# Attention's end, the middle stage and the last stage put in another order: turns ahead of waits, maxima between gate products, roots by ScalarE, four query banks

## The chip, the cores and the metric

The kernel runs on the 8 cores of one Trainium2 chip. Each core runs the same program on its own 4 of the 32 sequences; the cores do not talk to each other. The time is that of the slowest core, in microseconds of the device, median of several executions. A profile holds the engines of one execution: PE (TensorE), DVE (VectorE), ACT (ScalarE), POOL (GpSimd) and SP (SyncE), with the clock that was granted to PE as a share of its full speed.

## What is computed

Two transformer layers on x of 32 × 64 × 256, each a cross-attention and a feed-forward block, with quantised weights and activations:

```python
    x = x + _L0_xattn_ref(_layernorm(x), ctx, ...)   # 16 heads of 16, int8-like q, k, v and weights over 2048 keys
    x = x + _L0_ffn_ref(_layernorm(x), w1, g1, w2, g2, w3, g3)
    x = x + _L1_xattn_ref(_layernorm(x), ctx, itok, ...)   # latent keys, rope, window of 8, 16 heads of 128
    x = x + _L1_ffn_ref(_layernorm(x), w_gate_up, w_proj)

    # _L0_ffn_ref: every linear layer rounds its rows to 127 steps of their largest element
    swish = jax.nn.silu(_linear_bit(x, w1, g1))
    h = swish * _linear_bit(x, w2, g2)
    return _linear_bit(h, w3, g3)

    # _L1_ffn_ref: weights are rounded to -1, 0, 1 in groups of 64, times the group's mean size
    gate, up = jnp.split(jnp.einsum('bsd,hd->bsh', x, ternary_quant(w_gate_up)), 2, axis=-1)
    return jnp.einsum('bsh,dh->bsd', rms_norm(jax.nn.silu(gate) * up), ternary_quant(w_proj))
```

## The kernel before

Each core holds its 256 rows as two tiles of 128 (t = 0, 1), and weights with the contracted dimension on the 128 partitions. The program is a row of stages. In each, every engine has its own list of instructions, written out by hand; engines wait for each other by semaphores only (`wait_ge`), and a list is worked off strictly in order, so whatever stands behind a waiting instruction waits too. A stage ends for all engines when the last one is through. Three stages are touched.

**Attention of layer 0** (`l0_attention`). 32 turns n (16 heads × 2 tiles). Per turn: PE scores 2048 keys in two halves (L1024), DVE scales each half and takes the row's extreme (L1077), a bias follows (L1082), ACT takes the exponential to bytes (L1106), PE turns the bytes in pairs as 16-bit words (L1034), ACT or DVE (`by_vec`) copies the words out of PSUM (L1000, L998), POOL spreads them to bf16 (L1145), and PE weighs the values (L1048). At the end the last turn's words go past POOL, by DVE (L1097) and ACT (L1119). PE also spreads the latent keys of layer 1 there (`prepare.spread`, L848 and L852), DVE rotates them (L876, L878). `keep_warm` issues products whose results nobody reads (L949).

**Middle stage** (`l0_project_ffn`). Projection of the attention (`attended`, L1325), the norm, gates and ups per (tile, half) n = 0 to 3 (`gate_up`, L1463; ACT's Silu L1257; DVE's product L1360), POOL's gain (L1410), DVE's largest element (L1367), steps (L1370), rounded rows (L1375 to L1378), turns (L1486), the last product (L1494), the next norm, and the compressed queries qc (L1513 to L1399). Beside it, the stage prepares layer 1: it folds weights (L887, L901, L928, copied out by `move_queries`, `move_folded`, `move_keys`), and POOL rounds the weights of layer 1's feed-forward in six pieces, called groups n = 0 to 5 of 1024 columns, in place in `g_w`. A group needs its sums (DVE, `group_sums`, L668) and scales (DVE, `group_scales`, L678 to L680), then on POOL a product with the inverse scale (L688), the ternary pair (L689, L690), a product with the scale (L697), and the detour of two sums (L710, L711). PE turns a finished group (`turn_groups`, L726) and ACT copies it out (`move_groups`, L734, L737).

**Last stage** (`l1_attention_ffn`). Queries in eight rotations, 4 heads × one tile each (`rotate`, L1792), each into one PSUM bank, multiplied by the table on DVE (`rope`, L1656); latent scores (L1798) and rotary scores (L1805) per sequence b = 0 to 3; softmax on DVE and ACT (`shift`, `divide`), turns (L1817), weighing (L1823), projection (L1828), the norm, three bf16 parts of the normed rows (`cut`, `rest_of`, `low` L1711), gates and ups (L1847), turns (L1859), last products (L1866), and the output. POOL rounds groups 2 to 5 meanwhile.

What orders the work around the change: in the middle stage POOL takes groups 0 and 1 (up to the ternary pair), then the four gains, then waits for the rounded rows (`h16_ready`), finishes group 1 and takes group 2 up to its ternary pair. In the last stage the second tile's rotations share two banks, by

```python
                need(pe, rope_ready, n - 1)
```

so rotation n waits for the DVE product of rotation n − 2.

## Time and profile before

| | us |
|---|---|
| median of 3 runs (lowest, highest) | 265.69 (264.36, 267.39) |
| profiled execution | 264.83 |
| its spans, 8 cores | 260.8 to 263.0 (cores 3 and 6: 263.0) |
| busy on core 6: PE, DVE, ACT, POOL | 203.1, 212.0, 175.5, 164.6 |

The profiled execution's time is a little longer than the longest span, since it holds what lies before the first and after the last instruction. The busy times are sums over all stages and say little on any one of them; the rows further down are from the timeline of single stretches. A row of the timeline gives the start from the span's beginning, the busy time, the engine, the line, the operation, what it writes and reads, how many instructions were merged, and in brackets the engine's idle time ahead of it with what ended that.

### The profile page before, as it was taken

What the parts mean: (1) busy time and instruction counts of PE and PEld (TensorE: products, weight loads), DVE (VectorE), ACT (ScalarE), POOL (GpSimd) and SP (SyncE); (2) the same over time, 40 slices, a digit from 0 to 9 for tenths busy, and PEclk for the clock granted to TensorE, in tenths of its full rate; (3) what the DMA queues carried; (4) which work ended last, traced back from release to release, by engine and by line L of the source; (5) the groups of instructions that cost most, each with busy time, mean ns of one, the idle gap of its engine ahead of it and who ended that gap; (6) DMA issues with size and microseconds to landing.
All of it is one profiled execution on the core that took longest, in us unless ns stands there. A gap on an engine that the chain in (4) does not pass through costs nothing. (4 is left out here: it accounts for less than half of the span.)

```text
span 263.0 us, 4864 instructions; the slowest of 8 cores (260.8 to 263.0 us)
## 1 busy us (share of the span) xinstructions
PE 203.1 (77%) x1845; PEld 134.6 (51%) x1865; DVE 212.0 (81%) x455; ACT 175.5 (67%) x214; POOL 164.6 (63%) x116
## 2 busy tenths in 40 slices
PE   4589999847576786776859668768688979997885
PEld 3466666537134444443436346524458737763474
DVE  1748588896998999999999996679985967848655
ACT  3316878897798999999998995489682003473320
POOL 8003563630535888788898676997498959997000
PEclk9999999997995899999997989979997977999999
DMA  3999300000699991000000000200000000000001
GB/s 72 299 245 313 111 1 0 2 0 2 104 155 258 227 325 43 0 2 0 2 0 2 4 1 16 66 0 2 0 1 2 2 0 0 0 2 0 0 2 40
DMA packets 9908, 15.15 MB, mean 58 GB/s; under 512 B 1341, under 2 KB 7549, under 8 KB 9662
## 3 DMA queue, kind: packets, MB, share of 16 engines
q1 hardware_dynamic: 7550, 13.28, 18.0%
q0 software_dynamic: 2336, 1.57, 4.8%
q8 instruction: 15, 0.25, 0.4%
q14 instruction: 7, 0.06, 0.1%
HBM read 16.16 MB, written 0.26 MB: 62 GB/s over the span
## 5 line engine op out<-in xcount | busy, mean ns | idle before, releaser
L1077 DVE TENSOR_SCALAR_CACHE_REDUCE neg_scores<-ps_s,neg_q_step 128x1024 f32<-128x1024 f32 x64 | 80.2, 1279 | 3.4 <-PE ps_s L1024 3.4
L1145 POOL TENSOR_SCALAR probsT<-words 128x2048 bf16<-128x2048 uint8 x31 | 58.5, 1897 | 21.6 <-ACT words L1000 13.3
L1106 ACT ACTIVATE probs<-neg_scores,exp_bias 128x2048 uint8<-128x2048 f32 x32 | 63.8, 1996 | 2.5 <-DVE exp_bias L1082 2.5
L1024 PE MATMUL ps_s<-kT,qT 128*128 128x512 bf16 x114 | 34.9, 405 | 9.0 <-DVE neg_scores L1077 5.9
L1034 PE MATMUL ps_w<-ident,probs 128*128 128x128 bf16 x244 | 20.0, 228 | 15.1 <-DVE words L998 9.4
L1034 PEld LDWEIGHTS ps_w<-ident,probs 128*128 128x128 bf16 x244 | 15.8, 103 | 28.4 <-issue 25.6
L538 POOL TENSOR_TENSOR rest<-kf,parts 128x1024 f32<-128x1024 f32 x4 | 8.5, 2128 | 24.2 <-ACT parts L454 24.2
L1000 ACT ACTIVATE words<-ps_w 128x1024 uint16<-128x1024 uint16 x20 | 20.3, 1016 | 3.4 <-PE ps_w L1034 3.4
L354 PE MATMUL ps_k<-w_qkv,condT 128*128 128x256 f32 x64 | 18.9, 431 | 4.6 <-DMA condT<-in_condT 4.3
L1048 PE MATMUL ps_o<-v_int,probsT 128*128 128x16 bf16 x512 | 17.7, 171 | 4.2 <-POOL probsT L1145 2.3
L1024 PEld LDWEIGHTS ps_s<-kT,qT 128*128 128x128 bf16 x128 | 9.2, 99 | 22.0 <-DVE neg_scores L1077 16.4
L1048 PEld LDWEIGHTS ps_o<-v_int,probsT 128*128 128x128 bf16 x512 | 16.3, 98 | 4.8 <-POOL probsT L1145 2.6
L354 PEld LDWEIGHTS ps_k<-w_qkv,condT 128*128 128x128 f32 x64 | 12.5, 216 | 9.1 <-issue 6.8
L697 POOL TENSOR_TENSOR g_hat<-g_hat,g_scale 128x1024 bf16<-128x1024 bf16 x6 | 11.4, 1895 | 5.2 <-DVE f_h L1378 4.4
L385 PE MATMUL ps_v<-condT,w_qkv 128*128 128x512 f32 x32 | 14.5, 595 | 0.0
L688 POOL TENSOR_TENSOR g_hat<-g_w,g_inv 128x1024 bf16<-128x1024 bf16 x6 | 11.4, 1900 | 2.8 <-POOLq L1015 2.4
L710 POOL TENSOR_TENSOR g_hat<-g_hat,g_w 128x1024 bf16<-128x1024 bf16 x6 | 12.8, 2133 | 0.4
L711 POOL TENSOR_TENSOR g_w<-g_w,g_hat 128x1024 bf16<-128x1024 bf16 x6 | 12.7, 2118 | 0.5
L406 PE MATMUL ps_t<-ident,parts 128*128 128x128 bf16 x128 | 9.1, 231 | 4.2 <-DVE kT L590 2.6
L540 POOL TENSOR_TENSOR parts<-rest,parts 128x1024 bf16<-128x1024 f32 x4 | 8.5, 2130 | 5.3 <-ACT parts L458 5.3
L573 DVE TENSOR_REDUCE ps_small<-ps_k 128x64 f32<-128x1024 f32 x4 | 4.9, 1229 | 8.1 <-PE ps_k L341 8.1
L406 PEld LDWEIGHTS ps_t<-ident,parts 128*128 128x128 bf16 x128 | 8.1, 103 | 5.7 <-DVE kT L590 3.0
(323 smaller groups left out, 477.6 us busy)
## 6 DMA issues: line engine op xcount, KB each, us to landing
w_o<-in_W_oH SPq DMA_DIRECT2D x1, 2048.0 KB, 24.1
condT<-in_condT SPq DMA_DIRECT2D x3, 512.0 KB, 8.6
w<-in_L_ffn_w1T SPq DMA_DIRECT2D x1, 1024.0 KB, 13.5
w<-in_L_ffn_w2T SPq DMA_DIRECT2D x1, 1024.0 KB, 15.6
w<-in_L_ffn_w3T SPq DMA_DIRECT2D x1, 1024.0 KB, 18.2
g_w<-in_L_ffn_w_gate_up POOLq DMA_DIRECT2D x1, 1024.0 KB, 15.6
uqT<-in_W_uqT SPq DMA_DIRECT2D x1, 768.0 KB, 11.8
wqr<-in_W_qr_twice SPq DMA_DIRECT2D x1, 768.0 KB, 20.5
```

Source lines behind the costliest of these rows:

```text
L354: pe.matmul(ps_k[:, i, :], condT[:, b, tok], w[:, b, D:2 * D], start=(b == 0), stop=False)
L385: last = pe.matmul(ps_v[n % 2][:], w[:, b, 2 * D + c * P:2 * D + (c + 1) * P], condT[:, b, j * 512:(j + 1) * 512], start=(b == 0), stop=(b ...
L406: last = pe.transpose(ps_t[i % TURNED][:, a, :], rows[:, a, :], k.ident16[:])
L710: link(pool.tensor_tensor(hat, hat, w, ALU.subtract))
L711: pool.tensor_tensor(w, w, hat, ALU.add).then_inc(k.g_made, 1)
L1000: eng.activation(to, source, ACT.Copy).then_inc(words_by_act, 1)
L1024: last = pe.matmul(ps_s[m % SLOTS][:, j * 512:(j + 1) * 512], k.qT[:, t, h % 2, h // 2, :], k.kT[:, h // 2, cols], start=True, stop=True)
L1034: last = pe.transpose(to, rows[:, b * P:(b + 1) * P], k.ident16[:])
L1048: last = pe.matmul(k.ps_o[:, n * HD0:(n + 1) * HD0], probsT[:, n % BUFS, b, r, :], k.v_int[:, b, r, h * HD0:(h + 1) * HD0], start=(b + r = ...
L1077: vec.tensor_scalar(neg[:, n % NEGS, c * HALF:(c + 1) * HALF], ps_s[m % SLOTS][:], k.neg_q_step[:, t, h:h + 1], None, ALU.mult, ALU.min, a ...
L1106: act.activation(probs[:, n % BUFS, :], neg[:, n % NEGS, :], ACT.Exp, bias=bias[:, n % BUFS:n % BUFS + 1], scale=-1.0, accum_out=k.expsum[ ...
L1145: pool.tensor_scalar(probsT[:, n % BUFS], flat(words[:, n % WORD_BUFS]).bitcast(U8).rearrange("p (b n r) -> p b r n", r=2, n=P), 1.0, 0.0, ...
```

## The change

In **attention's end** word copies of turn 28 go from ACT to DVE, between the last two halves to be scaled. PE's wait for all scaled halves moves behind turn 29. The spread of the latent keys moves from behind turn 31 to ahead of the weighing that follows turn 30. One of two group sums goes behind the last word copy, the other and the scales go to the middle stage.

In the **middle stage** the scales of group 0, the sums and scales of group 1 stand behind the attention rows on DVE. DVE takes the largest elements between the gate products. POOL takes gains 0 and 1 ahead of group 1's ternary pair and leaves group 2's ternary pair to the last stage. PE gets seven more products that keep it busy. DVE copies the turned rows ahead of two small operations. The next norm's root is taken by ACT (Sqrt), with one correcting step on DVE in place of three iterations, and the copies of folded keys and of group 0 go behind that.

In the **last stage** the second tile's rotations have four banks and no wait, the scores wait per four heads, and the turns of groups 4 and 5 go to another bank and ahead of other work.

```diff
     def by_vec(n):
-        return n % BY_VEC == BY_VEC - 1 or n >= N0 - 3
+        return n % BY_VEC == BY_VEC - 1 or n >= N0 - 4
...
             for n in range(N0 + 5):
-                if n == N0:
-
-                    pe.wait_ge(scaled, 2 * N0)
                 if n < N0:
                     score(n, 0)
                     score(n, 1)
                 if 3 <= n < N0 + 3:
                     turn(n - 3)
+                if n == N0:
+                    pe.wait_ge(scaled, 2 * N0)
+                if n == N0 + 1:
+                    prepare.spread(pe)
                 if n >= 5:
                     weigh(n - 5)
...
-                if n == N0 + 2:
-                    prepare.spread(pe)
...
-                if n in (N0 + 1, N0 + 2):
-                    group_sums(k, vec, n - N0 - 1, n - N0)
-                if n >= 4 and by_vec(n - 4):
+                if n >= 4 and by_vec(n - 4) and n != N0:
                     move_words(vec, n - 4)
...
+                if n == N0 - 1:
+                    move_words(vec, N0 - 4)
                 if n < N0:
                     scale(n, 1)
+            group_sums(k, vec, 0, 1)
             wait_last(vec)
             vec.tensor_copy(*last_spread(0)).then_inc(last_probsT, 1)
-            group_scales(k, vec, 0, 2)
             prepare.rotate_keys(vec)
...
-            move_groups(k, act, 0, ps_g[0])
             for t in range(NT):
                 centre(t)
+            act.wait_ge(var2_ready, 1)
+            for t in range(NT):
+                act.activation(root2[:, t:t + 1], k.norm2["var"][:, t:t + 1], ACT.Sqrt).then_inc(root2_ready, 1)
             act.wait_ge(xc_turned, 1)
             act.activation(xcT[:], ps_xc, ACT.Copy).then_inc(xcT_ready, 1)
+            move_groups(k, act, 0, ps_g[0])
...
+            group_scales(k, vec, 0, 1)
+            group_sums(k, vec, 1, 2, to=ps_sums1)
+            group_scales(k, vec, 1, 2, sums=ps_sums1)
...
+            gate(0)
+            gate(1)
+            group_sums(k, vec, 2, 3, to=ps_sums)
+            group_scales(k, vec, 2, 3, sums=ps_sums)
+            largest_half(0)
+            gate(2)
+            largest_half(1)
+            gate(3)
+            largest_half(2)
+            link(vec.tensor_scalar(hmax[:, cols[0]], hmax2[:, 0, 0:1], hmax2[:, 0, 1:2], None, ALU.max))
+            largest_half(3)
+            link(vec.tensor_scalar(hmax[:, cols[1]], hmax2[:, 1, 0:1], hmax2[:, 1, 1:2], None, ALU.max))
...
+            vec.wait_ge(h_turned, 1)
+            vec.tensor_copy(hT[:, 0], ps_hT[0]).then_inc(hT_by_vec, 1)
             link(*[vec.reciprocal(hover[:, c], hfloor[:, c]) for c in cols])
...
-            layernorm_scale(k, vec, k.norm2, shift=False)
...
+            move_keys_by_vec(k, vec, 1, ps_kk[KEYS_TO[1]])
...
+            vec.wait_ge(root2_ready, NT)
+            link(*[vec.reciprocal(k.rstd[:, c], root2[:, c]) for c in cols])
+            link(*[vec.tensor_scalar(k.norm2["tmp"][:, c], k.rstd[:, c], k.rstd[:, c], half_var[:, c], ALU.mult, ALU.mult) for c in cols])
+            link(*[vec.tensor_scalar(k.rstd[:, c], k.norm2["tmp"][:, c], 1.5, k.rstd[:, c], ALU.add, ALU.mult) for c in cols])
...
+            pe.wait_ge(k.vo_moved, 1)
+            keep_warm(pe, ps_h[2][:, 0], k.ident16[:], k.tern[:, 0, 0:512], 4)
             turn_rows(1)
+            keep_warm(pe, ps_h[2][:, 0], k.ident16[:], k.tern[:, 0, 0:512], 3)
...
-            pe.wait_ge(k.kk_by_vec, 1)
-            turn_groups(k, pe, 0, ps_g[0])
...
+            pe.wait_ge(k.kk_by_vec, 1)
+            turn_groups(k, pe, 0, ps_g[0])
             turn_groups(k, pe, 1, ps_g[1])
...
-            for banks in ((flat(ps_q[0][:]), flat(ps_q[1][:])), (flat(ps_q[2][:]), flat(ps_x[:])))]
+            for banks in ((flat(ps_q[0][:]), flat(ps_q[1][:])), (flat(ps_q[2][:]), flat(ps_x[:]), ps_p0[:], ps_o0[:]))]
...
-                need(pe, rope_ready, n - 1)
+                if t == 0:
+                    need(pe, rope_ready, n - 1)
...
-                pe.wait_ge(rope_ready, G * (b // 2 + 1))
                 for h in range(H1):
+                    if h % 4 == 0:
+                        pe.wait_ge(rope_ready, G * (b // 2) + h // 4 + 1)
...
-                if n % 2:
-                    pe.wait_ge(k.g_moved, NR - 2 + (n + 1) // 2)
...
+            turn_groups(k, pe, 4, ps_g4[2])
             turn_h(0)
             gate_up(2)
-            turn_groups(k, pe, 4, ps_g4[1])
             turn_h(1)
+            pe.wait_ge(k.g_moved, NR - 1)
+            turn_groups(k, pe, 5, ps_g4[2])
             gate_up(3)
-            pe.wait_ge(hT_ready, 2)
-            turn_groups(k, pe, 5, ps_g4[1])
             turn_h(2)
```

PE at attention's end before, from turn 30 on (ps_s and ident,probs: a turn; probsT: a weighing; kvT: the spread):

```order
L1034 MATMUL ps_s<-ident,probs 128x128 x8
L1048 MATMUL ps_o<-v_int,probsT 128x16 x16
L949 MATMUL ps_s<-kT,ident 128x512
L1034 MATMUL ps_w<-ident,probs 128x128 x4
L1034 MATMUL ps_s<-ident,probs 128x128 x4
L1048 MATMUL ps_o<-v_int,probsT 128x16 x16
L949 MATMUL ps_s<-kT,ident 128x512 x2
L848 MATMUL ps_s<-kvT,w_kr 128x256 x2
L852 MATMUL ps_s<-ident,kvT 64x64 x8
L1048 MATMUL ps_o<-v_int,probsT 128x16 x32
```

The same place now:

```order
L1040 MATMUL ps_s<-ident,probs 128x128 x8
L854 MATMUL ps_s<-kvT,w_kr 128x256 x2
L858 MATMUL ps_s<-ident,kvT 64x64 x8
L1054 MATMUL ps_o<-v_int,probsT 128x16 x16
L1040 MATMUL ps_w<-ident,probs 128x128 x4
L1040 MATMUL ps_s<-ident,probs 128x128 x4
L1054 MATMUL ps_o<-v_int,probsT 128x16 x16
L955 MATMUL ps_s<-kT,ident 128x512 x2
L1054 MATMUL ps_o<-v_int,probsT 128x16 x32
```

The two rows of the spread stand ahead of turn 31 (four turns into ps_w and four into ps_s) and no longer between it and the last weighings.

POOL in the middle stage before, from group 1's first product on (g_hat and g_q: a group's work; f_hg: the gains):

```order
L688 TENSOR_TENSOR g_hat<-g_w,g_inv 128x1024
L689 TENSOR_SCALAR g_q<-g_hat 128x1024
L690 TENSOR_SCALAR g_hat<-g_q 128x1024
L1410 TENSOR_TENSOR f_hg<-f_h,gain 128x512 x4
L697 TENSOR_TENSOR g_hat<-g_hat,g_scale 128x1024
L710 TENSOR_TENSOR g_hat<-g_hat,g_w 128x1024
L711 TENSOR_TENSOR g_w<-g_w,g_hat 128x1024
L688 TENSOR_TENSOR g_hat<-g_w,g_inv 128x1024
L689 TENSOR_SCALAR g_q<-g_hat 128x1024
L690 TENSOR_SCALAR g_hat<-g_q 128x1024
```

The same place now:

```order
L687 TENSOR_TENSOR g_hat<-g_w,g_inv 128x1024
L1443 TENSOR_TENSOR f_hg<-f_h,gain 128x512 x2
L694 TENSOR_SCALAR g_q<-g_hat 128x1024
L695 TENSOR_SCALAR g_hat<-g_q 128x1024
L1443 TENSOR_TENSOR f_hg<-f_h,gain 128x512 x2
L702 TENSOR_TENSOR g_hat<-g_hat,g_scale 128x1024
L716 TENSOR_TENSOR g_hat<-g_hat,g_w 128x1024
L717 TENSOR_TENSOR g_w<-g_w,g_hat 128x1024
L687 TENSOR_TENSOR g_hat<-g_w,g_inv 128x1024
```

The ternary pair of group 1 stands between the gains; that of group 2 has left the stage.

PE in the last stage before, from the second tile's rotations on (ps_aq2, ps_ax: the banks they write):

```order
L1792 MATMUL ps_aq2<-qc,wqr 128x128 x4
L1792 MATMUL ps_ax<-qc,wqr 128x128 x4
L1792 MATMUL ps_aq2<-qc,wqr 128x128 x4
L1792 MATMUL ps_ax<-qc,wqr 128x128 x4
L1798 MATMUL ps_aq0<-kk,qc 64x512 x2
```

The same place now:

```order
L1833 MATMUL ps_aq2<-qc,wqr 128x128 x4
L1833 MATMUL ps_ax<-qc,wqr 128x128 x4
L1833 MATMUL ps_ap<-qc,wqr 128x128 x4
L1833 MATMUL ps_ao<-qc,wqr 128x128 x4
L1839 MATMUL ps_aq0<-kk,qc 64x512 x2
```

The order of the products is the same; the third and fourth write to banks of their own.

## Rows read from the trace of the kernel before

**Rows 1.** The view of the cores: span and mean granted clock.

```profile
core 3: 263.0 us, clock 0.955
```

**Rows 2.** Timeline of core 3 at attention's end, PE and DVE: start, busy us.

```profile
157.87 0.61 PE L1034 MATMUL ps_s<-ident,probs 128*128 128x128 bf16 x8 [0.61 <-DVE words L998]
...
159.42 0.40 PE L1034 MATMUL ps_w<-ident,probs 128*128 128x128 bf16 x4 [0.33 <-ACT probs L1106]
...
160.08 1.22 DVE L1097 CAST probsT<-ps_w 128x1024 bf16<-128x1024 uint8 x1 [0.64 <-PE ps_s L1034]
...
160.80 1.13 PE L848 MATMUL ps_s<-kvT,w_kr 64*128 64x256 f32 x4
...
162.47 0.96 PE L1048 MATMUL ps_o<-v_int,probsT 128*128 128x16 bf16 x32
```

**Rows 3.** Timeline of core 3, middle stage, POOL and DVE.

```profile
163.81 1.90 POOL L688 TENSOR_TENSOR g_hat<-g_w,g_inv 128x1024 bf16<-128x1024 bf16 x1 [2.25 <-POOLq L1015]
...
164.21 0.76 DVE L1318 TENSOR_TENSOR attn_rows<-ps_o,share 128x256 f32<-128x256 f32 x2
...
167.63 0.42 DVE L1325 TENSOR_TENSOR x<-ps_fh,x 128x256 f32<-128x256 f32 x1 [2.66 <-PE ps_fh L1438]
...
178.67 3.80 POOL L1410 TENSOR_TENSOR f_hg<-f_h,gain 128x512 f32<-128x512 f32 x3
...
182.90 1.27 POOL L1410 TENSOR_TENSOR f_hg<-f_h,gain 128x512 f32<-128x512 f32 x1 [0.44 <-DVE f_h L1360]
...
186.11 0.34 DVE L1370 TENSOR_SCALAR f_hstep<-f_hmax,f_hfloor 128x1 f32<-128x1 f32 x2
```

**Rows 4.** Timeline of core 3, end of the middle stage.

```profile
188.91 1.89 POOL L697 TENSOR_TENSOR g_hat<-g_hat,g_scale 128x1024 bf16<-128x1024 bf16 x1 [4.73 <-DVE f_h L1378]
...
195.26 0.62 PE L726 MATMUL ps_o<-ident,g_w 128*128 128x128 bf16 x8
...
198.39 1.04 POOL L690 TENSOR_SCALAR g_hat<-g_q 128x1024 bf16<-128x1024 int8 x1
...
199.92 1.28 ACT L1588 ACT_TABLE_LOAD   x1 [1.27 <-PEq L1232]
```

**Rows 5.** Timeline of core 3, last stage, rotations and scores.

```profile
206.74 1.94 PE L1798 MATMUL ps_as<-kk,qc 96*64 96x512 f32 x8
...
210.48 1.16 PE L1792 MATMUL ps_aq<-qc,wqr 96*128 96x128 f32 x8
...
215.11 1.16 PE L1792 MATMUL ps_ax<-qc,wqr 96*128 96x128 f32 x8 [1.49 <-DVE a_qr L1656]
...
217.66 0.20 DVE L1670 RECIPROCAL a_total<-a_total 128x8 f32<-128x8 f32 x1
...
219.31 2.35 PE L1805 MATMUL ps_aq<-kT,a_qr 128*64 128x64 f32 x64
...
220.78 0.69 DVE L1662 SCALAR_TENSOR_TENSOR a_sm<-ps_aq,mask 128x512 f32<-128x512 f32 x1 [2.92 <-PE ps_aq L1805]
```

**Rows 6.** Busy time by stretch, core 3: PE, PEld, DVE, ACT, POOL, granted clock.

```profile
217.00:220.00 3.00, 3.00 (x20) 1.17 (x18) 0.83 (x3) 0.00 (x0) 2.13 (x3) 0.50 0.00 0
```

**Rows 7.** Timeline, low part and POOL: first two core 6, last two core 3.

```profile
235.25 1.90 POOL L697 TENSOR_TENSOR g_hat<-g_hat,g_scale 128x1024 bf16<-128x1024 bf16 x1
...
235.38 2.05 DVE L1711 TENSOR_TENSOR h_parts<-h_rest,h_parts 128x256 bf16<-128x256 f32 x1 [0.48 <-ACT h_parts L1625]
...
233.97 1.90 POOL L688 TENSOR_TENSOR g_hat<-g_w,g_inv 128x1024 bf16<-128x1024 bf16 x1
...
236.76 0.51 DVE L1711 TENSOR_TENSOR h_parts<-h_rest,h_parts 128x256 bf16<-128x256 f32 x1 [0.48 <-ACT h_parts L1625]
```

**Rows 8.** Timeline of core 3, last stage: POOL's last group, PE's turn, last products.

```profile
242.43 2.12 POOL L711 TENSOR_TENSOR g_w<-g_w,g_hat 128x1024 bf16<-128x1024 bf16 x1
...
247.53 0.66 PE L1859 MATMUL ps_ao<-ident,h_h 128*128 128x128 f32 x4 [1.16 <-ACT wpT L737]
...
252.38 3.72 PE L1866 MATMUL ps_ax<-wpT,h_hT 128*128 128x256 f32 x16 [0.71 <-ACT wpT L737]
```

77 lines of the change are left out of this document (43 added, 34 removed).

## The prediction

> **What bounds the kernel now.** First the view of the cores: core 3 has the longest span, 263.0 us [rows 1], shared with core 6, which is the page's. The profiled execution took 264.83 us, 1.83 more than that span, and lies 0.86 under the median of the runs (265.69). I sum on core 3: it comes to the low part of the first norm (L1711) at 236.76, core 6 at 235.38 [rows 7], so what shortens the last stage on both leaves core 3 last. The reader should then take the chain of waits, which stays on PE and DVE in the last stage, and the timeline of each stage's end, and ask at each place which wait ends last.
>
> Attention ends on PE. The last turn starts at 159.42 as soon as ScalarE's exponential is done; VectorE copies its words from 160.08; the spread of the latent keys (160.80) and the last weighing (162.47 to 163.43) come last [rows 2]. The middle stage starts at 163.81. GpSimd works there without a pause until the gate products: its three gains start at 178.67, the fourth at 182.90 after 0.44 idle, and the steps of the hidden rows (L1370) follow at 186.11 [rows 3]. GpSimd then rounds group 1 from 188.91, PE turns it at 195.26, and GpSimd's own last piece ends the stage (198.39 + 1.04 = 199.43; next stage 199.92) [rows 4]. In the last stage VectorE is free at 217.66 + 0.20 = 217.86 but idles 2.92 us until PE has scored the second pair of sequences [rows 5]. PE in turn had waited 1.49 us for a query bank, and from 217 to 220 it ran at the granted clock 0.50, its 1.2 GHz level [rows 5, 6].
>
> **Attention's end.** Word copy 28 moves from ScalarE to VectorE, the first wait on all scores moves behind a turn, one group sum leaves, the other and the scales go behind the waits. Upstream this can give between nothing and the 0.61 us that PE idled for words ahead of turn 30 [rows 2]; I take 0.3. But the spread, 162.47 − 160.80 = 1.67 us, now stands ahead of turn 31, with one weighing (half of the 0.96) behind it. So turn 30 ends at 158.2, the spread at 159.85, the weighing at 160.3; turn 31 starts 0.9 later than before. Its copy starts 0.66 later still (as 159.42 to 160.08) and takes 1.22: 162.2. The rotation of the keys, two products over 512 and 256 columns, is bounded by L1318 (0.76 for two of 256): about 1.1, to 163.3. Before, the end was 163.43. The term is −0.1, with bounds −0.4 and +0.2.
>
> **Middle stage.** The scales of group 0 now follow VectorE's products L1318, which end at 164.97. Three small operations of some 0.2 us each bring that to 165.65, where GpSimd may start instead of 163.81 [rows 3]: 1.84 late. For VectorE itself the two sets of scales and the group sum (about 0.7 + 1.2 + 0.7) cost nothing: it idled 2.66 us before L1325 [rows 3]; without that cover they would add 2.6 to the path. GpSimd's list up to the fourth gain keeps its length. The ternary pair (two of 1.04, as in row 198.39 [rows 4]) only moves between gain 1 and gain 2, so gains 0 and 1 start near 178.3, where their inputs are long made, and the last gain ends at 185.6 instead of 182.90 + 1.27 = 184.17: 1.84 less the 0.44 idle, which disappears. VectorE gives part of that back, as its maxima lie between the gates: after the last gain only one maximum and two small operations remain (0.95 us), where 186.11 − 184.17 = 1.94 passed before. Steps: 186.6, +0.5. The bounds are 0 (GpSimd catches up) and +1.84 (nothing is given back).
>
> The seven products that keep PE busy stand ahead of turn 1 and gate 2. Gates 2 and 3 come later by them, but GpSimd is not at gain 2 before 183, so they lie beside its work; without that cover they would cost their own length. The earlier copy of the turned rows and the reciprocal of a root by ScalarE in place of three iterations shorten VectorE and PE by some 0.65 us, but this saving ends at PE's queue: the products L1513 still stand behind the turn of group 1, and that waits for GpSimd's three operations after the steps (row 188.91 to row 195.26, 6.35 us) [rows 4]. So I cost it at nothing until the stage's end. There the ternary pair of group 2 moves out of GpSimd's list (−2.16), and the last to finish becomes ScalarE, which now has group copy 0 behind the wait for VectorE's key copies: about 199.1 instead of 199.43. Term −0.35, bounds −0.8 and 0. In the last stage GpSimd starts with that pair and is 2.16 later, until it waits for VectorE's sums as before.
>
> **Last stage.** PE starts the second set of rotations at 210.48; with four banks nothing stops it. Four at 1.0 to 1.16 end at 214.5 to 215.1. The latent scores took 1.94 at the high level for the first pair [rows 5]: 216.5 to 217.1. The scores of one sequence take 1.0 to 1.2 more (half of L1805's 2.35 [rows 5]); the waits by head group find VectorE done. So PE is ready at 217.5 to 218.3, as VectorE becomes free at 217.86: the 2.92 us go, and PE's own chain gains 2.9 to 3.3. I take 3.2 at the second norm.
>
> Behind it two waits for ScalarE's copies of turned groups go: 1.16 ahead of turn 1 and 0.71 ahead of the last products [rows 8]. In their place PE waits for GpSimd's last group ahead of gate 3: it is made at 242.43 + 2.12 = 244.55, and PE would be there at 247.53 − 1.16 − 3.2 + 0.5 = 243.7. From 244.6 on it needs what lay between 247.53 and 252.38, less turn 1 (0.5) and the 0.71: 3.65. The last products start at 248.25 instead of 252.38. What follows is unchanged. Term −4.2, bounds −2.2 and −4.5.
>
> **Sum.** −0.1 + 0.5 − 0.35 − 4.2 = −4.15: span 258.85 on core 3, execution 260.7, and 261.5 on the scale of the median.
>
> **Rivals.** (a) *VectorE is held by GpSimd.* On core 6 the low part of the first norm (L1711, two inputs in SBUF) took 2.05 us, beginning 0.13 after a GpSimd product of 1.90 began; on core 3, after GpSimd's product had ended at 235.87, 0.51 [rows 7]. Moved 2.9 to 3.3 forward, core 3's comes at 233.5 to 233.9, and GpSimd's next product starts at 233.97 to 235.87. By these rows a start 0.2 to 0.5 late costs 2.0; as PE then reaches gate 3 at 245.7 instead of 244.6, the end loses about 1.2: 262.7. The Trainium skill, "GPSIMD Engine Reference", section "1. Specifications", says that GpSimd shares its SBUF interfaces with VectorE and contends with VectorE instructions that have two SBUF inputs. By that rule the hold must come wherever the two overlap (262.7), without it 261.5; the two durations agree with it.
>
> (b) *The clock stays low, so the banks don't help.* If PE again runs at 0.50 from the latent scores on, they take up to 3.9 instead of 1.94 and the first scores double too: PE is ready 2 to 3 later, and only some 0.3 of the 2.92 goes. The waits for the copies still go; the last products start near 250.2: 263.5. For it: [rows 6]. Against it: the low stretch follows PE's idle 1.49, which goes. The Trainium skill, "TensorE: Matmul & The Clock Gate", Part 1, calls the throttled level the default that activity releases; the trace agrees as far as the low stretch follows the wait.
>
> (c) *GpSimd becomes the bound, and the kernel slower.* Gate 3 now stands behind the turn of the last group. If GpSimd were late there, each us would count. It decides from 244.55 + 4.1 = 248.7 on; at 2 us past that point the time is 267.7. For it: GpSimd starts 1.84 late in the middle and gets 2.16 more to do. Against it: it idled before the sums in this stage until VectorE's sums of 217.86, which don't move.
>
> (d) *The middle stage gives it all through.* GpSimd's lag is hidden and the earlier rows count: 0.9 better, 260.6.
>
> **Chances.** Forecast 0.55, (a) 0.18, (b) 0.14, (c) 0.04, (d) 0.09. The forecast is 261.5. The range 258.9 to 264.4 holds (a), (b) and (d), with 0.7 to either side for the unknown terms, and leaves out (c) and the tails. One per cent, 2.66 us, is about what a measurement of this kernel can tell from no change: faster means under 263.0. That holds for the forecast, (d) and most of (a): 0.76. Within one per cent are the rest of (a) and most of (b): 0.19. Slower: 0.05.
>
> **What would show it.** Right: spread ahead of turn 31 and a middle stage that starts within 0.4 of before; GpSimd's first product some 1.8 after that start, and the steps (now in another line than L1370) 0.3 to 1.0 later after that start; the stage's end on ScalarE; no VectorE idle over 0.5 us ahead of the third shift, and PE at the high level there; gate 3's products right behind the turn of the last group, which waits for GpSimd. Wrong: a low stretch in the second scores (b), a low part of 2 us (a), or steps more than 1.5 later, which would mean that GpSimd's lag isn't given back.

## The result and the profile after

The changed kernel took 263.88 us (median of 20 executions; lowest 260.06, highest 267.95), that of before 267.26 beside it (20 executions). The ratio is 0.9897, with a 95% interval of 0.9859 to 0.9934. The prediction was 261.5 against 265.69, a ratio of 0.984. So the kernel became faster, by 1.0% where 1.6% was forecast. The time lies inside the range of 258.9 to 264.4, but the forecast's ratio of 0.984 lies outside the measured interval, and the way there was not the one described. By the prediction's own line, faster meant under 263.0; the gain stands just at the one per cent that it called hard to tell from no change. (Ratios, and the spans of cores over several executions, are taken from executions in the fast state alone, here 11 of the 20; the times are medians over all.)

The view of the cores of the profiled execution (264.88 us) shows first what is new: span and mean granted clock.

```profile
core 0: 255.3 us, clock 0.966
core 1: 263.0 us, clock 0.909
core 2: 257.0 us, clock 0.973
core 3: 257.4 us, clock 0.940
core 4: 255.2 us, clock 0.966
core 5: 256.7 us, clock 0.973
core 6: 261.1 us, clock 0.928
core 7: 257.5 us, clock 0.947
```

Before, the eight spans lay within 2.2 us, 260.8 to 263.0. Now they lie 7.8 apart, and the longest spans have the lowest clocks. The profiled execution is not one of the 11, but they show the same: 15 of their 88 cores had a mean clock under 0.93; the mean span of these is 261.2, that of the other 73 is 256.1. In 10 of the 11 the slowest core is one of the 15. The median core went from 261.6 (26 executions of before, first group of experiments) to 256.5, which is 5.1 us; the slowest of eight went from 263.9 to 261.3 in the mean, which is 2.5.

Where the two kinds of cores part is read from seven rows on one engine, DVE: the last scale of attention and the one before it, the attention rows, the steps of the hidden rows, the copy of the compressed queries, the first totals of the softmax, the last write. First core 3 before (start, busy us; its attention rows and steps stand in [rows 3]):

```profile
153.13 1.28 DVE L1077 TENSOR_SCALAR_CACHE_REDUCE neg_scores<-ps_s,neg_q_step 128x1024 f32<-128x1024 f32 x1
154.47 1.27 DVE L1077 TENSOR_SCALAR_CACHE_REDUCE neg_scores<-ps_s,neg_q_step 128x1024 f32<-128x1024 f32 x1
198.21 0.42 DVE L1399 COPY qc<-ps_fh 96x256 f32<-96x256 f32 x1 [0.41 <-PE ps_fh L1517]
214.97 0.67 DVE L1669 TENSOR_REDUCE a_total<-a_ex 128x8 f32<-128x512 f32 x1
260.31 0.48 DVE L1751 SCALAR_TENSOR_TENSOR x<-ps_as,h_rms,x 128x256 f32<-128x256 f32 x1
```

Then the same places of the change on core 0, whose clock stayed high, with POOL's first product of the middle stage, the low part and PE's turn of the last group among them:

```profile
150.98 1.27 DVE L1082 TENSOR_SCALAR_CACHE_REDUCE neg_scores<-ps_s,neg_q_step 128x1024 f32<-128x1024 f32 x1
152.91 1.27 DVE L1082 TENSOR_SCALAR_CACHE_REDUCE neg_scores<-ps_s,neg_q_step 128x1024 f32<-128x1024 f32 x1
161.66 0.76 DVE L1329 TENSOR_TENSOR attn_rows<-ps_o,share 128x256 f32<-128x256 f32 x2
163.07 1.90 POOL L687 TENSOR_TENSOR g_hat<-g_w,g_inv 128x1024 bf16<-128x1024 bf16 x1 [4.19 <-DVE g_inv L680]
183.97 0.33 DVE L1394 TENSOR_SCALAR f_hstep<-f_hmax,f_hfloor 128x1 f32<-128x1 f32 x2
196.77 0.42 DVE L1432 COPY qc<-ps_fh 96x256 f32<-96x256 f32 x1 [0.41 <-PE ps_fh L1556]
210.71 0.68 DVE L1708 TENSOR_REDUCE a_total<-a_ex 128x8 f32<-128x512 f32 x1
229.84 0.83 DVE L1750 TENSOR_TENSOR h_parts<-h_rest,h_parts 128x256 bf16<-128x256 f32 x1 [0.48 <-ACT h_parts L1664]
241.42 0.61 PE L732 MATMUL ps_as<-ident,g_w 128*128 128x128 bf16 x8 [1.34 <-POOL g_w L717]
252.71 0.48 DVE L1790 SCALAR_TENSOR_TENSOR x<-ps_as,h_rms,x 128x256 f32<-128x256 f32 x1
```

And on core 1, the slowest:

```profile
152.88 1.28 DVE L1082 TENSOR_SCALAR_CACHE_REDUCE neg_scores<-ps_s,neg_q_step 128x1024 f32<-128x1024 f32 x1
154.81 1.27 DVE L1082 TENSOR_SCALAR_CACHE_REDUCE neg_scores<-ps_s,neg_q_step 128x1024 f32<-128x1024 f32 x1
166.16 0.76 DVE L1329 TENSOR_TENSOR attn_rows<-ps_o,share 128x256 f32<-128x256 f32 x2
188.99 0.21 DVE L1394 TENSOR_SCALAR f_hstep<-f_hmax,f_hfloor 128x1 f32<-128x1 f32 x1
200.74 0.42 DVE L1432 COPY qc<-ps_fh 96x256 f32<-96x256 f32 x1 [0.41 <-PE ps_fh L1556]
219.13 0.67 DVE L1708 TENSOR_REDUCE a_total<-a_ex 128x8 f32<-128x512 f32 x1
260.37 0.48 DVE L1790 SCALAR_TENSOR_TENSOR x<-ps_as,h_rms,x 128x256 f32<-128x256 f32 x1
```

The differences from row to row, in us:

| | before, core 3 | change, core 0 | change, core 1 |
|---|---|---|---|
| last scale but one to last scale | 1.34 | 1.93 | 1.93 |
| last scale to attention rows | 9.74 | 8.75 | 11.35 |
| rows to steps | 21.90 | 22.31 | 22.83 |
| steps to queries' copy | 12.10 | 12.80 | 11.75 |
| copy to first totals | 16.76 | 13.94 | 18.39 |
| totals to last write | 45.34 | 42.00 | 41.24 |
| sum | 107.18 | 101.73 | 107.49 |

The first line is there because the change itself puts a word copy (0.68 us busy) between the last two scales. Its last scale stands 0.6 later for that reason alone, so a gain counted from the last scale is 0.6 too large: attention's end is 0.4 shorter on core 0 (11.08 to 10.68), not 1.0. The experiments below were planned with times from the last scale; where an old order of attention's end is compared with the new one, the times are also given from the last scale but one.

Core 0 gains 5.4 us and core 1 loses 0.3. Core 1 loses to core 0 in two stretches, attention's end (2.6) and the first rotations and scores (4.5). The view of stretches says why. Its columns are PE, PEld, DVE, ACT, POOL with their counts, then the granted clock, the DMA's share and GB/s; core 0, then core 6, which has the same two stretches as core 1:

```profile
core 0 of [0, 1, 2, 3, 4, 5, 6, 7], span 255.3 us
155.00:160.00 5.00, 4.90 (x99) 3.86 (x98) 3.40 (x5) 3.11 (x5) 3.77 (x2) 1.00 0.01 3
203.00:214.00 11.00, 10.86 (x176) 8.53 (x172) 10.42 (x20) 1.26 (x2) 10.51 (x7) 1.00 0.01 1
...
core 6 of [0, 1, 2, 3, 4, 5, 6, 7], span 261.1 us
155.00:160.00 5.00, 5.00 (x42) 3.29 (x40) 2.01 (x3) 1.73 (x2) 3.93 (x3) 0.50 0.00 0
203.00:211.00 8.00, 8.00 (x51) 5.31 (x52) 4.09 (x10) 0.00 (x0) 7.73 (x4) 0.50 0.00 0
```

On core 6 PE works without a pause, at 0.50, its 1.2 GHz level, and does in 5 us 42 products where core 0 does 99. The low stretch of attention's end lasts 13.6 us (154 to 168 on core 6), and four cores have it: 1, 3, 6 and 7. The one in the rotations lasts about 10 us on cores 1 and 6. In before's profile a stretch that began at 153 to 157 on cores 4 to 7 ended after 3.4 us.

### The profile page after: what moved, and what is told of

Read it like the earlier page. It is cut to its first block and busy times, and to the rows that moved or that the text cites. A ratio compares the mean times of both kernels' runs of the same rounds, so it can differ in the third digit from the quotient of the medians.

```text
span 263.0 us, 4893 instructions; the slowest of 8 cores (255.2 to 263.0 us)
## 1 busy us (share of the span) xinstructions
PE 209.8 (80%) x1871; PEld 137.3 (52%) x1871; DVE 209.4 (80%) x451; ACT 175.1 (67%) x215; POOL 164.9 (63%) x116
## 5 line engine op out<-in xcount | busy, mean ns | idle before, releaser
L1030 PE MATMUL ps_s<-kT,qT 128*128 128x512 bf16 x128 | 38.1, 403 | 7.7 <-DVE neg_scores L1082 5.9
L1006 ACT ACTIVATE words<-ps_w 128x1024 uint16<-128x1024 uint16 x19 | 19.3, 1017 | 3.4 <-PE ps_w L1040 3.4
L1054 PEld LDWEIGHTS ps_o<-v_int,probsT 128*128 128x128 bf16 x512 | 16.6, 99 | 6.1 <-POOL probsT L1150 2.6
L1631 ACT ACTIVATE a_ex<-a_sm 128x512 f32<-128x512 f32 x4 | 2.5, 626 | 14.2 <-DVE a_sm L1704 14.2
```

The source lines that it names most:

```text
L1006: eng.activation(to, source, ACT.Copy).then_inc(words_by_act, 1)
L1030: last = pe.matmul(ps_s[m % SLOTS][:, j * 512:(j + 1) * 512], k.qT[:, t, h % 2, h // 2, :], k.kT[:, h // 2, cols], start=True, stop=True)
L1054: last = pe.matmul(k.ps_o[:, n * HD0:(n + 1) * HD0], probsT[:, n % BUFS, b, r, :], k.v_int[:, b, r, h * HD0:(h + 1) * HD0], start=(b + r = ...
```

## The experiments

Two theories are compared first. The *clock theory* says that the change shortens every core whose clock stays high, but lets others stay low at attention's end and in the rotations, and that the slowest core sets the time. The *size theory* says that the prediction's terms were simply too large on every core. Each kernel's time is the median of its executions (their number; how many of them count for the ratio). The median core and the mean of the slowest core are taken from those that count, and the ratio is to the kernel before on the same chip.

| kernel | us | median core | slowest core | ratio |
|---|---|---|---|---|
| the change | 263.88 (20; 11) | 256.5 | 261.3 | 0.9897 [0.9859, 0.9934] |
| before_again | 266.37 (12; 10) | 261.5 | 264.2 | 1.0018 [0.9977, 1.0059] |
| last_only | 261.65 (6; 5) | 256.6 | 259.4 | 0.9837 [0.9770, 0.9904] |
| first_two | 268.14 (12; 9) | 262.3 | 266.0 | 1.0081 [1.0043, 1.0119] |
| spread_back | 262.99 (12; 6) | 257.3 | 259.8 | 0.9847 [0.9807, 0.9887] |
| keep_one | 263.57 (4; 3) | 257.9 | 260.9 | 0.9879 [0.9813, 0.9944] |
| att_undone | 261.45 (6; 5) | 255.3 | 259.4 | 0.9839 [0.9795, 0.9883] |
| warm_gap | 259.68 (6; 6) | 256.1 | 257.9 | 0.9780 [0.9745, 0.9814] |
| warm_rot | 260.41 (7; 6) | 257.1 | 258.5 | 0.9804 [0.9771, 0.9837] |
| warm_both | 259.43 (5; 5) | 255.9 | 257.6 | 0.9770 [0.9735, 0.9804] |
| warm_both_2 | 260.14 (6; 5) | 255.7 | 258.0 | 0.9762 [0.9711, 0.9814] |
| scales_early | 258.88 (6; 6) | 256.0 | 257.6 | 0.9754 [0.9694, 0.9814] |
| three_gaps | 259.85 (6; 6) | 256.5 | 258.2 | 0.9778 [0.9728, 0.9829] |
| no_seven | 260.15 (5; 3) | 255.5 | 257.7 | 0.9761 [0.9681, 0.9840] |
| two_banks | 262.64 (4; 4) | 257.3 | 260.4 | 0.9851 [0.9765, 0.9937] |
| before_warm | 266.28 (6; 2) | 258.0 | 260.2 | 0.9855 [0.9787, 0.9923] |
| undone_warm | 259.26 (7; 6) | 255.0 | 257.7 | 0.9765 [0.9711, 0.9820] |
| undone_both | 257.74 (6; 6) | 254.4 | 256.0 | 0.9689 [0.9650, 0.9729] |

### The kernel before, by cores

Edit: none.

> The kernel before, unchanged, for the span and clock of each of its cores in many executions. In the profile of the change the cores differ by 7.8 us (255.2 to 263.0), in that of before by 2.2 (260.8 to 263.0). Clock theory: the change shortens every core whose TensorE keeps the high clock by 5 to 6 us, but lets other cores fall into long low stretches (11 to 14 us at the end of attention, 10 us in the rotations), and the slowest core sets the time. Then the cores of this kernel lie close together: nearly all between 259.5 and 264, none under 259. Size theory (rival): the cores of before scatter as widely as after, and the sum of the prediction was simply too large on every core. Then single cores lie 5 us or more under the slowest here too.

Its cores lie at 261.5 in the median, half of them between 260.6 and 262.8, the slowest at 264.2. The lowest of its 80 spans that count is 258.1 and the highest 266.1, so "none under 259" missed (4 of 80), and in the profile core 7 too had an end of attention of 12.12 us and rotations of 18.63. So long low stretches are not new. What is new is how often they decide: the slowest core stands 2.7 over the median core here and 4.8 over it with the change, and a core lay 5 us or more under the slowest in 4 of 10 executions here and in 10 of 11 of the change.

### The last stage alone, and the rest alone

last_only, from before, takes the edits of the last stage alone:

```diff
-            for banks in ((flat(ps_q[0][:]), flat(ps_q[1][:])), (flat(ps_q[2][:]), flat(ps_x[:])))]
+            for banks in ((flat(ps_q[0][:]), flat(ps_q[1][:])), (flat(ps_q[2][:]), flat(ps_x[:]), ps_p0[:], ps_o0[:]))]
...
-                need(pe, rope_ready, n - 1)
+                if t == 0:
+                    need(pe, rope_ready, n - 1)
...
+            turn_groups(k, pe, 4, ps_g4[2])
```

first_two, from before, takes the edits of attention's end and of the middle stage, and in the last stage the ternary pair that was moved there:

```diff
-            group_scales(k, vec, 0, 2)
...
+            ternary_groups(k, pool)
```

> The kernel before with the last stage's edits alone (four query banks, waits by head group, order of the turned groups); attention's end and the middle stage are those of before, and the ternary pair of group 2 stays in the middle stage. Clock theory: the last stage gives its 3.3 to 6 us on most cores, and no core is low for 11 to 14 us at attention's end, since that end is the old one; a ratio to before of 0.975 to 0.985, better than the whole change. Size theory: the last stage is worth less than the 4.2 us of the prediction on every core; 0.988 to 0.992, as the whole change.

> The complement: attention's end and the middle stage of the change (the ternary pair of group 2 stands in the last stage), with the last stage's banks, waits and turned groups as before. Clock theory: on cores that are low before the last scores, the end of attention takes 11.3 instead of 9.9 us from the last scale to the attention rows, elsewhere 8.8 instead of 9.7; the slowest core is one of the former: ratio 0.998 to 1.010. Size theory: the prediction had these parts at +0.05 us together: 0.998 to 1.002, with all cores alike within 2 us.

The last stage alone gives 0.9837, or 4.3 us of 265.7: the prediction's term of −4.2 by size. Attention's end and the middle stage give 1.0081 [1.0043, 1.0119], which is 2.2 us slower, where the prediction had them at +0.05. That settles which part took the gain away. The size theory falls for the last stage, and the clock theory's ranges hold for both. One of its details missed: core 1 of last_only, with the old end of attention, had a low stretch of 13.6 us there.

### TensorE's order at attention's end

spread_back, from the change:

```diff
+                if n == N0:
+                    pe.wait_ge(scaled, 2 * N0)
...
-                if n == N0 + 1:
-                    prepare.spread(pe)
...
-                    keep_warm(pe, ps_s[1][:, 512:1024], k.ident16[:], k.kT[:, 0, 0:512], (2, 0, 2)[n - N0])
+                    keep_warm(pe, ps_s[1][:, 512:1024], k.ident16[:], k.kT[:, 0, 0:512], (2, 1, 2)[n - N0])
+                if n == N0 + 2:
+                    prepare.spread(pe)
```

keep_one, from the change:

```diff
-                    keep_warm(pe, ps_s[1][:, 512:1024], k.ident16[:], k.kT[:, 0, 0:512], (2, 0, 2)[n - N0])
+                    keep_warm(pe, ps_s[1][:, 512:1024], k.ident16[:], k.kT[:, 0, 0:512], (2, 1, 2)[n - N0])
```

> The whole change, but TensorE's queue at attention's end as before: the wait for all scores ahead of turn 29, the spread of the latent keys behind turn 31, and 2, 1, 2 products that keep TensorE busy. VectorE's and ScalarE's edits there stay. Clock theory: the spread's many small products, moved into a stretch that is already low, are what keeps the clock low from 154 to 168; moved back, the low stretch at 154 ends after 3 to 4 us as in before, and the slowest cores gain 2 to 3 us: ratio to before 0.975 to 0.985. Order theory (the prediction's): the spread ahead of turn 31 only costs or gives some tenths: within 0.4 us of the whole change, 0.988 to 0.992.

> The whole change with 2, 1, 2 products instead of 2, 0, 2 at attention's end; the spread stays ahead of turn 31. If the one dropped product is what lets the clock stay low from 154 to 168, that stretch ends near 158 on the cores that fall, and the ratio is near that of the kernel with TensorE's old order, 0.982 to 0.987. If it is the place of the spread, some cores still take 11.3 us and the ratio is 0.987 to 0.994.

With PE's old order the ratio is 0.9847 (its interval overlaps the change's), and no core took over 9.89 us to the attention rows; the one long stretch is gone. With the spread in its new place and the dropped product given back, five of eight cores took 11.58 to 11.78 us, and the ratio is 0.9879. So it is the place of the spread (or of the wait that moved with it; the two were not tried apart), and not the dropped product. The other profiles bear it out. Low stretches of 10 us or more at attention's end stand on 18 of 32 cores in the four kernels with the spread ahead of turn 31 and no filling there (the change, first_two, keep_one, warm_rot), and on 2 of 56 in the seven with PE's old order and no filling. The length of PE's idle time alone does not decide it: ahead of turn 29 it is 2.76 us on core 0 of spread_back and 1.65 in the change. The rotations' long stretch stayed in spread_back: five cores took 18.67 to 18.71 us from the copy to the totals.

### TensorE's idle time filled

warm_gap, from the change:

```diff
+                if n == N0:
+                    pe.wait_ge(scaled, 2 * N0 - 2)
+                    keep_warm(pe, ps_s[1][:, 512:1024], k.ident16[:], k.kT[:, 0, 0:512], 6)
                 if 3 <= n < N0 + 3:
                     turn(n - 3)
```

warm_rot, from the change (warm_both and warm_both_2 have both edits):

```diff
             last.then_inc(qc_turned, 1)
+            keep_warm(pe, ps_h[1][:, 0], k.ident16[:], k.tern[:, 0, 0:512], 6)
```

> The whole change, plus six products of 512 columns in TensorE's idle 1.65 us ahead of turn 29 (they wait for all but the last two scales, which are done there; at the high level one took 0.21 us in this kernel, six 1.28). Their results are overwritten. Clock theory: the fall at 154 on four of eight cores follows that idle time, and with it filled fewer or no cores go low there; the end of attention then takes 8.8 us (last scale to attention rows) instead of 11.3 on nearly all cores, and the slowest core loses 2 us or more: ratio to before 0.970 to 0.982. Debt theory (rival): cores that were low at 137 fall again at 154 whatever TensorE does in that gap; then four of eight cores still take 11.3 us, and the ratio is that of the whole change, 0.987 to 0.993, or a few tenths of a us worse.

> The whole change, plus six products of 512 columns at the end of TensorE's queue of the middle stage, where it idles 1.6 to 1.8 us until the last stage begins. Their results are read by nobody. Clock theory: the low stretches of 3 and 10 us that begin at 201 to 204 follow that idle time; with it filled, the time from the query rows' copy to the first group of totals is 13.7 to 13.9 us on nearly all cores, none at 18.4: ratio 0.978 to 0.986. Debt theory: the long stretch comes on cores that were low at 154, whatever TensorE does at 199; the ratio stays 0.987 to 0.993.

> The whole change with both sets of six products. Clock theory: no core has a long low stretch; all cores take what the undisturbed ones of the change took, spans 254.5 to 257.5, and the slowest is near 257: ratio 0.962 to 0.974. Debt theory: 0.987 to 0.995.

Six products that compute nothing give 0.9780 at the one place and 0.9804 at the other, twelve at both give 0.9770, where the change without them had 0.9897. Twelve are thus not shown to be better than six. In warm_gap all eight cores took 8.74 to 8.76 us to the attention rows, those that were low at 137 too. Core 6 of it in the same stretch as above:

```profile
155.00:160.00 5.00, 5.00 (x99) 3.79 (x95) 3.40 (x4) 3.12 (x4) 4.18 (x3) 1.00 0.01 3
```

In warm_rot six cores still took 11.33 to 11.36 us there, but none more than 13.95 from the copy to the totals. Each filling thus removes the long stretch behind it, on cores that were low before it too: the debt theory falls at both places. Warm_rot leaves attention's end as it was. In warm_gap three cores are still low in the rotations, but for 3.4 us (15.19 from the copy to the totals). The slowest core of warm_both stands 1.8 over the median core, against 4.8; with either filling alone it is 1.8 and 1.5. The expected 0.962 to 0.974 was too hopeful: other low stretches stay, one at 186 to 190 on three cores.

### Attention's end undone, and GpSimd's late start

att_undone is the change with attention's end as before, and in the middle stage:

```diff
-            group_scales(k, vec, 0, 1)
-            group_sums(k, vec, 1, 2, to=ps_sums1)
-            group_scales(k, vec, 1, 2, sums=ps_sums1)
```

scales_early, from warm_both:

```diff
             group_sums(k, vec, 0, 1)
+            group_scales(k, vec, 0, 1)
             wait_last(vec)
...
-            group_scales(k, vec, 0, 1)
             group_sums(k, vec, 1, 2, to=ps_sums1)
```

> The change with all of attention's end as before (orders of TensorE and VectorE, group sums and the scales of groups 0 and 1 there); middle and last stage are the changed ones. Clock theory: the loss lies in attention's end alone, so this is as good as the last stage alone (0.984) or better by the middle stage's few tenths: 0.978 to 0.985. If the middle stage is what loses (GpSimd's list, the seven products), it stays at 0.987 to 0.993.

> The change with both sets of six products, and the scales of group 0 moved back into VectorE's idle 0.81 us ahead of its last copy at attention's end, so that GpSimd starts the middle stage on time. Cores without a low stretch took 22.30 us from the attention rows to the steps with the late scales and 21.13 with attention's end as before. Lag theory: the late scales cost the 1.17 us of that difference; the time from rows to steps falls from 22.3 to 21.0 to 21.5, and the ratio to before from 0.977 to 0.971 to 0.974. Rival: the earlier end of attention (8.75 against 9.74 us) is what the middle stage can't use, whatever the scales do; 22.0 or more, 0.976 to 0.978.

att_undone gives 0.9839. On its cores with a high clock the end of attention takes 9.75 us again, but rows to steps only 21.13, where the change takes 22.30: together 30.88 against 31.05. Counted from the last scale but one, the steps come at 32.20 there and at 32.98 in the change, 0.8 later, though the change's attention rows come 0.4 earlier. The earlier end goes with a later start of POOL, 1.41 after the attention rows in the change (161.66 to 163.07) and 0.40 ahead of them before [rows 3]. Counted from the last scale but one, POOL starts at 10.68 before and in att_undone, and at 12.09 in the change.

scales_early was meant to have both, and it missed: POOL did start 1.0 earlier, but rows to steps fell to 21.78 on the best core only and grew to 22.67 or more on six, and the end of attention grew from 8.75 to 9.55. All eight cores had low stretches between 161 and 169, so what the late scales cost by themselves stays open. The scales are not free there, either. Its timeline, core 0, POOL and DVE:

```profile
154.74 5.81 POOL L1154 TENSOR_SCALAR probsT<-words 128x2048 bf16<-128x2048 uint8 x3 [0.70 <-DVE words L1004]
159.34 1.23 DVE L678 TENSOR_SCALAR g_inv<-g_inv 128x16 f32<-128x16 f32 x1
```

The first of the small operations, which took 0.16 us in warm_both, lasted until 160.57, 0.02 after POOL's three spreads had ended (160.55). On cores 1, 2 and 5 it ended 0.02 to 0.03 after them.

### The costs put at nothing, and the banks

no_seven, from warm_both:

```diff
-            keep_warm(pe, ps_h[2][:, 0], k.ident16[:], k.tern[:, 0, 0:512], 4)
             turn_rows(1)
-            keep_warm(pe, ps_h[2][:, 0], k.ident16[:], k.tern[:, 0, 0:512], 3)
```

two_banks, from warm_both:

```diff
-            for banks in ((flat(ps_q[0][:]), flat(ps_q[1][:])), (flat(ps_q[2][:]), flat(ps_x[:]), ps_p0[:], ps_o0[:]))]
+            for banks in ((flat(ps_q[0][:]), flat(ps_q[1][:])), (flat(ps_q[2][:]), flat(ps_x[:])))]
-                if t == 0:
+                if t == 0 or g >= 2:
                     need(pe, rope_ready, n - 1)
```

three_gaps, from scales_early:

```diff
             fold_values(k, pe, 3, ps_vo[1])
+            keep_warm(pe, ps_h[1][:, 0], k.ident16[:], k.tern[:, 0, 0:512], 8)
```

> The change with both sets of six products, without the change's seven products around turn 1 of the middle stage, which the prediction costed at nothing. Cover theory: they lie beside GpSimd's work, and without them the steps stand within 0.2 us of where they were: ratio 0.975 to 0.979. Clock theory: they hold the clock up, and without them more cores go low near 176 and take 0.5 us longer from rows to steps: ratio 0.978 to 0.982.

> The change with both sets of six products, but with two banks for the second set of rotations, as before (the waits by head group and the order of the turned groups stay changed). The prediction gave the banks 3.2 us up to the second norm, and the turned groups' waits about 1. Banks theory: VectorE idles over 2 us ahead of the third shift again, and the time from the first totals to the last write is 44 to 45.5 us instead of 42: ratio 0.986 to 0.990. Rival: with the high clock held, the query banks hardly matter, and under 1 us is lost: 0.977 to 0.981.

> As the kernel with the scales of group 0 early, plus eight products of 512 columns in TensorE's idle 2.34 us ahead of the turns of the hidden rows. Clock theory: cores that go low at 186 to 190 take 12.8 us from the steps to the query rows' copy, the others 11.75; with this idle time filled, none takes over 12: the slowest core gains some 0.5 to 1 us, ratio 0.968 to 0.973. Rival: eight products end too late or the low stretch only comes later, and the ratio is that of the kernel without them or 0.002 higher.

no_seven: 0.9761, and rows to steps 22.29 to 22.60 as with them; they cost nothing and bring nothing that these runs show. two_banks: 0.9851, with an interval that overlaps warm_both's (from 0.9765; up to 0.9804) and a ratio between the ranges of its two theories; the trace tells more. Its cores are of two kinds, by the third shift (DVE; first core 2, then core 1):

```profile
218.65 0.69 DVE L1705 SCALAR_TENSOR_TENSOR a_sm<-ps_aq,mask 128x512 f32<-128x512 f32 x1 [3.67 <-PE ps_aq L1851]
...
212.22 0.69 DVE L1705 SCALAR_TENSOR_TENSOR a_sm<-ps_aq,mask 128x512 f32<-128x512 f32 x1 [1.25 <-PE ps_aq L1851]
```

Five cores went low at about 211 and took 44.68 to 44.84 us from the totals to the last write; three stayed high and took 42.43 to 42.47, against 41.97 with four banks. So the wait for a bank costs 0.5 us by itself, and 2.8 with the low stretch that follows it. The stretch goes with the two banks in every profile: in the 2 us behind the first totals the clock falls on 32 of 40 cores with two banks (before, before_again, before_warm, first_two, two_banks) and on none of 112 with four. three_gaps had nothing to remove: scales_early already had no low stretch at 186 to 190 on any core (11.75 from steps to copy on all eight), and with the eight products it takes 12.03 to 12.21; 0.9778, no gain.

### How much is the clock's alone, and the best version

before_warm (from before) and undone_warm (from att_undone):

```diff
             last.then_inc(qc_turned, 1)
+            keep_warm(pe, ps_h[1][:, 0], k.ident16[:], k.tern[:, 0, 0:512], 6)
```

undone_both, from undone_warm:

```diff
                 if n == N0:
+                    pe.wait_ge(scaled, 2 * N0 - 2)
+                    keep_warm(pe, ps_s[1][:, 512:1024], k.ident16[:], k.kT[:, 0, 0:512], 8)
                     pe.wait_ge(scaled, 2 * N0)
```

> The kernel before with one thing added: six products of 512 columns at the end of TensorE's queue of the middle stage, where it idles until the last stage. Most cores of before go low at 197 for 6 to 7 us and take 16.6 us from the query rows' copy to the first totals; the change's undisturbed cores took 13.9. Clock theory: most of those 2.7 us are the clock's and come without any of the change's edits: 13.8 to 15 us in that stretch, ratio 0.985 to 0.992. Wait theory: they came from the change's waits and banks; 16 us or more, 0.996 to 1.004.

> Attention's end as before, middle and last stage of the change, and six products at the end of the middle stage's queue. It sets what attention's end is worth with the clock held: with the changed end and both sets of products the ratio was 0.977 and the undisturbed cores took 98.5 to 99.9 us from the last scale to the last write. If GpSimd's late start gives back what the earlier end brings (8.75 + 22.3 against 9.75 + 21.1), this is 0.970 to 0.978 and 98.3 to 99.3 us; if the earlier end is a gain, 0.980 to 0.984.

> Attention's end as before with eight products of 512 columns in TensorE's idle 2.16 us ahead of turn 29, middle and last stage of the change, and six products at the end of the middle stage's queue. Without the eight, cores that went low at 154 to 158 took 10.1 to 10.5 us to the attention rows and up to 22.4 to the steps, the others 9.75 and 21.1 (sums of 98.3 and 100.3). Clock theory: all cores take about 98.3 us, and the slowest is 1 us or more earlier than without the eight: ratio 0.968 to 0.975. Rival: the low stretch only moves behind the eight products, and the ratio stays at 0.975 to 0.979.

> The whole change with both sets of six products once more, beside the kernel above on one chip: 0.974 to 0.980. If the end of attention of the change is worth anything with the clock held, this is the faster of the two; if GpSimd's late start gives it back, it is the slower one by up to 1 us.

before_warm takes 13.70 to 13.92 us from the copy to the totals on all cores, where four cores of before took 16.6 to 16.9: those 2.7 us are the clock's alone. Its time is inconclusive: the ratio says 0.9855, but only two of its six executions count for it, and the median over all six is 266.28 against 266.08. In its profile the stretch behind goes low at 210 to 214 on five cores, where PE has only two query banks.

The other three cores show what the order of before takes without those falls. Core 1 has the granted clock 1.00 from 158 to 255:

```profile
151.61 1.28 DVE L1077 TENSOR_SCALAR_CACHE_REDUCE neg_scores<-ps_s,neg_q_step 128x1024 f32<-128x1024 f32 x1
152.94 1.27 DVE L1077 TENSOR_SCALAR_CACHE_REDUCE neg_scores<-ps_s,neg_q_step 128x1024 f32<-128x1024 f32 x1
162.70 0.76 DVE L1318 TENSOR_TENSOR attn_rows<-ps_o,share 128x256 f32<-128x256 f32 x2
183.57 0.33 DVE L1370 TENSOR_SCALAR f_hstep<-f_hmax,f_hfloor 128x1 f32<-128x1 f32 x2
195.66 0.42 DVE L1399 COPY qc<-ps_fh 96x256 f32<-96x256 f32 x1 [0.41 <-PE ps_fh L1517]
209.57 0.68 DVE L1670 TENSOR_REDUCE a_total<-a_ex 128x8 f32<-128x512 f32 x1
253.66 0.48 DVE L1752 SCALAR_TENSOR_TENSOR x<-ps_as,h_rms,x 128x256 f32<-128x256 f32 x1
```

Beside it stand the fastest core of warm_both by this sum and a core of undone_both, in us:

| | before_warm, core 1 | warm_both, core 6 | undone_both, core 1 |
|---|---|---|---|
| last scale but one to attention rows | 11.09 | 10.68 | 11.06 |
| rows to steps | 20.87 | 22.30 | 21.12 |
| steps to queries' copy | 12.09 | 11.75 | 11.74 |
| copy to first totals | 13.91 | 13.74 | 13.74 |
| totals to last write | 44.09 | 41.96 | 41.97 |
| sum | 102.05 | 100.43 | 99.63 |

At the high level the change is worth 1.6 us, and 2.4 without its new end of attention. Core 3 of before, on which the prediction summed, took 107.18, so 5.1 us of its sum were the clock's.

undone_warm gives 0.9765, inside its first range: five cores take 98.3 to 98.4 us from the last scale to the last write, one 99.2 and two, low between 155 and 177, 100.3.

undone_both is the best version, 257.74 us and 0.9689 [0.9650, 0.9729], against 0.9762 [0.9711, 0.9814] for warm_both_2 beside it, which is slower by 2.4 us where up to 1 was expected. The cores of undone_both:

```profile
core 0: 255.0 us, clock 0.993
core 1: 253.6 us, clock 0.980
core 2: 253.4 us, clock 0.980
core 3: 255.8 us, clock 0.958
core 4: 253.6 us, clock 0.980
core 5: 254.0 us, clock 0.980
core 6: 253.9 us, clock 0.980
core 7: 253.7 us, clock 0.980
```

Seven of eight take 98.3 us from the last scale to the last write, and these have no low stretch between 130 and 250. Counted from the last scale but one, they take 99.6 to 99.7, and seven cores of warm_both_2 take 101.6 to 102.0. Of these 2.0 us, 0.8 lie ahead of the steps (32.98 against 32.20); the rest comes with a low stretch at 187 to 193, on those seven cores and on none here. That POOL's lag is also what brings on that stretch was not tested apart.

## Why the prediction missed, by its own steps

**What bounds the kernel.** "I sum on core 3" took one core's sum for the kernel's time. It holds as long as all cores move alike, and as long as the clock of that core does not change with the order. Here neither held, and this is the step that failed first: the forecast of 258.85 for the slowest span lies between six of the cores (255 to 257.5) and the two with both long stretches (261 and 263). No term of the sum was for the clock. The first two stages were put at +0.05 us together and cost 2.2 (first_two).

**Attention's end, −0.1 (bounds −0.4 and +0.2).** On cores that stayed high this held: counted from the last scale but one it is −0.4 (11.08 to 10.68). The change's core 0:

```profile
155.18 0.61 PE L1040 MATMUL ps_s<-ident,probs 128*128 128x128 bf16 x8
155.71 1.13 PE L854 MATMUL ps_s<-kvT,w_kr 64*128 64x256 f32 x4
...
157.80 0.38 PE L1040 MATMUL ps_w<-ident,probs 128*128 128x128 bf16 x4
```

Turn 30 starts 4.20 after the last scale but one (150.98), before 4.74 (157.87 less 153.13, [rows 2]): upstream gave 0.5, where I took 0.3. Turn 31 starts 6.82 after it, before 6.29, so 0.5 later; it was to come 0.9 later. From there to the attention rows it takes 3.86 instead of 4.79, since the spread is no longer behind it. On the four low cores the term is +2.2 (13.3), or +2.0 against cores 5 and 6 of before (11.2 and 11.3), which also fell at 153 to 155. The prediction weighed no clock here at all; this and the middle stage took the gain of the last stage back. What the runs put in its place: with the spread moved into the stretch that PE enters after idling 1.65 us, a core that falls there stays at 0.50 for 13.6 us. The old order (spread_back) or six products in the idle time (warm_gap) remove that.

**Middle stage, +0.5.** Right against core 3, in its parts too: rows to steps grew by 0.41 on core 0, POOL's start came 1.81 later against the attention rows (forecast 1.84), and from the last gain to the steps 1.07 us remained (forecast 0.95). But core 3 was low from 179.0 to 182.5, inside this stretch, and core 0 was not. Cores with the middle stage of before and no low stretch there take 20.87 to 20.89 (before_warm, cores 1, 5 and 7), so at the high level the term is +1.4. That +0.5 came out is in part luck. Of the 1.4, 1.2 go with the new end of attention (22.30 against att_undone's 21.13), the late scales among it. The seven products at nothing: right (no_seven).

**Stage's end, −0.35.** ScalarE ends the stage, as said, with the copy of group 1 that stands behind that of group 0. On core 1, high there, steps to copy went from 12.10 to 11.75. On core 0 it is 12.80, since a low stretch at 186 to 190 follows PE's wait for the hidden rows.

**Last stage, −4.2 (bounds −2.2 and −4.5).** Right in size as an average, by last_only's 4.3, and wrong in what it is made of. On core 0 it is 62.10 to 55.94, −6.2: −2.8 lie ahead of the totals, where I expected nothing (before was low from 199 to 206 there, core 0 is not), and −3.3 behind. On core 1 it is 59.63, −2.5. DVE's idle 2.92 ahead of the third shift went as forecast, and gate 3 does wait for POOL's last group, 1.34 us (forecast 0.9). But the 3.2 us put on the banks are 0.5 of waiting and 2.3 of clock (two_banks). At the high level, where core 1 of before_warm is the measure, the term is −2.3: 0.2 ahead of the totals and 2.1 behind. The rest of the 4.3 is a fall of the clock that before has on all eight cores between 211 and 217 and that four banks remove.

**Rivals.** (a) did not come: the low part took 0.83 and 0.42 us. (b) had the right cause and was tied to one place, the second scores, where the clock was high on core 0 (1.00 from 214 to 220). (c) and (d) did not come. The chance that the clock takes back a part of the gain somewhere, on some of eight cores, was not among them. The lower end of the range, 258.9, does not follow from its own terms either: (d) less 0.7 is 259.9.

The Trainium skill, "TensorE: Matmul & The Clock Gate", Part 1, calls the low level the default that activity releases. The trace agrees in that the long low stretches behind the two idle times were gone once these were filled. PE's busy share in the rows does not tell when the clock returns: on core 6 of the change PE was busy 5.00 of 5.00 us from 155 to 160 and stayed at 0.50 until 168.
